# Issuing the scratch stores of finished chunks from ScalarE instead of SyncE

**Profiler page.** The page is one execution under the profiler, slowest core; times in us unless marked ns, Lnnn a source line. Parts: engine busy times, 40 slices in busy tenths (PEclk is TensorE's granted clock), DMA queues, the critical chain, the costliest instruction groups (busy, mean ns, idle before and its releaser), DMA issues.

```text
span 1167.7 us, 14280 instructions; the slowest of 8 cores (1155.5 to 1167.7 us)
## 1 busy us (share of the span) xinstructions
PE 741.0 (63%) x6058; PEld 277.0 (24%) x6058; DVE 832.5 (71%) x487; ACT 752.8 (64%) x834; POOL 70.4 (6%) x52
## 2 busy tenths in 40 slices
PE   3565666666565556665666566664899999777500
PEld 0111111111111111111111111111456666631100
DVE  1666687677776777777767777778999998469800
ACT  3767777777777777777777777777688887300000
POOL 3000000000000000000000000000333331000000
PEclk8657666656666665556666656666799999987755
DMA  9999999999999999999999999999989991799999
GB/s 285 342 341 341 342 338 345 340 341 342 338 340 338 341 338 341 346 343 336 342 343 343 345 342 342 343 330 343 317 277 320 330 305 42 262 296 318 361 356 335
DMA packets 35486, 379.69 MB, mean 325 GB/s; under 512 B 4256, under 2 KB 4576, under 8 KB 6496
## 3 DMA queue, kind: packets, MB, share of 16 engines
q1 hardware_dynamic: 30240, 345.09, 87.3%
q10 hardware_dynamic: 4608, 33.56, 8.1%
q0 software_dynamic: 576, 0.15, 0.1%
HBM read 326.35 MB, written 52.43 MB: 324 GB/s over the span
## 4 chain that ended last, share of the span: by engine, by line
DMA 55%; DVE 18%; PE 13%; ACT 8%; issue 1%; SPq 0%; DVEq 0%
DMA ring<-in_x 47%; ACT ring L412 5%; DVE x L560 5%; DVE ring L702 4%; PE ps L843 4%; DMA area<-in_x 4%; DMA out<-ring 3%; PE ps L896 3%; DVE ring L818 2%; PE ps L916 1%; DMA ring<-x_scratch 1%; DVE area L685 1%; ACT ps L398 1%; DVE area L686 1%; DVE area L688 1%
## 5 line engine op out<-in xcount | busy, mean ns | idle before, releaser
L560 DVE TENSOR_REDUCE x<-ring 128x1 f32<-128x4096 f32 x98 | 432.9, 4420 | 181.3 <-ACT ring L412 181.3
L843 PE MATMUL ps<-ring,spare 128*32 128x512 f32 x1600 | 332.3, 969 | 158.8 <-DMA ring<-in_x 158.8
L412 ACT ACTIVATE ring<-ring,x 128x4096 f32<-128x4096 f32 x98 | 363.5, 3709 | 3.2
L398 ACT ACTIVATE ps<-ps 128x512 f32<-128x512 f32 x128 | 74.4, 581 | 132.2 <-PE ps L843 132.0
L560 DVE TENSOR_REDUCE x<-area 128x1 f32<-128x4096 f32 x27 | 119.2, 4420 | 46.1 <-ACT area L412 46.0
L865 PE MATMUL ps<-spare 128*128 128x1 f32 x256 | 62.9, 315 | 112.4 <-ACT ps L398 112.4
L843 PEld LDWEIGHTS ps<-ring,spare 128*32 128x32 f32 x1600 | 65.2, 145 | 272.9 <-issue 246.3
L865 PEld LDWEIGHTS ps<-spare 128*128 128x128 f32 x256 | 51.9, 253 | 320.2 <-ACT ps L398 320.2
L843 PE MATMUL ps<-area,spare 128*32 128x512 f32 x448 | 93.5, 978 | 44.1 <-DMA area<-in_x 43.9
L896 PE MATMUL ps<-area,spare 128*64 128x512 bf16 x768 | 98.7, 394 | 10.3 <-DVE area L695 6.0
L412 ACT ACTIVATE area<-area,x 128x4096 f32<-128x4096 f32 x27 | 100.1, 3709 | 0.9
(11 more groups left out here) (161 smaller groups left out, 421.5 us busy)
## 6 DMA issues: line engine op xcount, KB each, us to landing
ring<-in_x SPq DMA_DIRECT2D x98, 2048.0 KB, 42.0
area<-in_x SPq DMA_DIRECT2D x27, 2048.0 KB, 42.1
ring<-in_xo SPq DMA_DIRECT2D x32, 1024.0 KB, 10.5
out<-ring ACTq DMA_DIRECT2D x23, 1024.0 KB, 31.8
x_scratch<-ring SPq DMA_DIRECT2D x18, 1024.0 KB, 13.1
ring<-x_scratch SPq DMA_DIRECT2D x9, 1024.0 KB, 18.0
area<-x_scratch SPq DMA_DIRECT2D x8, 1024.0 KB, 7.8
out<-area ACTq DMA_DIRECT2D x8, 1024.0 KB, 40.8
```

Of the source, the lines that this page charges most:

```text
L398: act.activation(bank(n % 3), bank(n % 3), ACT.Identity, accum_out=partial_sums[:, n:n + 1]).then_inc(group_partial_sums_done, 1)
L412: act.activation(gslot(n % NGS), gslot(n % NGS), ACT.Square, bias=st(1, n), accum_out=last_squares[:, 4 * (n - LT):4 * (n - LT) + 1] if n ...
L560: nc.vector.tensor_reduce(most, gslot(n % NGS), AXX, ALU.max).then_inc(largest_square_done, 1)
L843: last = mm(bank(n % 3)[32 * g:32 * g + 32, :], negm_s, gslot(n % NGS)[:, j * HW:(j + 1) * HW], start=(j < 4), stop=(j >= 4))
```

**Starting point.**

| | before |
|---|---|
| median of 3 runs | 1169.39 us |
| profiled execution, its own time | 1169.47 us |
| its span, slowest core (core 2) | 1167.7 us |
| spans of the 8 cores | 1155.5 to 1167.7 us |
| PE / DVE / ACT / POOL busy, share of the span | 63% / 71% / 64% / 6% |
| issue to landing, loads of chunks (32) | 10.5 us median |
| issue to landing, stores to scratch (18) | 13.1 us median |

**Task.**

```python
def _gn(v, G=16, eps=1e-5):                      # v: (8, 32, 512, 512) f32
    g = v.reshape(B_, G, C_ // G, H_, W_)
    m = jnp.mean(g, axis=(2, 3, 4), keepdims=True)
    s = jnp.var(g, axis=(2, 3, 4), keepdims=True)
    return ((g - m) / jnp.sqrt(s + eps)).reshape(v.shape)

# layer 0: q(t) = clip(round(t * 127 / max|t|), -127, 127), one scale per tensor
x = x + (conv3x3(q(_gn(x)), q(weight)) * (sx * sw / 127**2) + bias)
# layer 1: low modes of rfft2 are mixed over channels by R, the others are zero
x = x + irfft2(scatter(einsum('ijab,ejab->eiab', R, rfft2(_gn(x))[low modes])))
```

**Patch.** ScalarE issues the store of chunk t on its own DMA queue, behind its wait for x1 of that chunk and the first of its two copies of turned blocks, and ahead of the sum of squares. SyncE issues no store any more: for each of the 18 chunks it waits until the store has landed and the transposes and the squares are done, and issues the load of the slot's next chunk.

```diff
-            for t in range(KEPT + 1):
-                if t < KEPT:
-                    sp.wait_ge(x1_half_done, 2 * t + 2)
-                    sp.dma_start(x1[t], xslot(t % XS)).then_inc(chunk_stored[t % XS], 16)
-                if t:
-                    sp.wait_ge(chunk_stored[(t - 1) % XS], ((t - 1) // XS + 1) * 16)
-                    sp.wait_ge(x1_transposed, 2 * t)
-                    sp.wait_ge(x1_squares_done, t)
-                    load(t + XS - 1)
+            for t in range(KEPT):
+                sp.wait_ge(chunk_stored[t % XS], (t // XS + 1) * 16)
+                sp.wait_ge(x1_transposed, 2 * t + 2)
+                sp.wait_ge(x1_squares_done, t + 1)
+                load(t + XS)
...
             def squared(t):
                 act.wait_ge(x1_half_done, 2 * t + 2)
+                if t < KEPT:
+                    act.dma_start(x1[t], xslot(t % XS)).then_inc(chunk_stored[t % XS], 16)
                 act.activation(square_scrap, xslot(t % XS), ACT.Square, bias=qtab[:, 3:4],
                                accum_out=square_sums[:, t:t + 1]).then_inc(x1_squares_done, 1)
```

**Effect.** Change in run time: +0.39%.

With the change the kernel takes 1173.22 us (median of 8 runs, 1170.54 to 1177.14) against 1169.38 us (8 runs of the kernel before, 1166.53 to 1170.38): a ratio of 1.0039, 95% interval 1.0025 to 1.0053, so about 4 us slower. The profiled execution took 1174.8 us, its slowest core (core 3) a span of 1172.7 us, against 1167.7 us before (core 2).

A forecast was written before the change was run, and what follows sets the result against it. The prediction took TensorE to pace the convolution stage and DMA to limit the output. From 1169.4 us it took 1.4 us for earlier loads, added 0 us for ScalarE's issues: 1168.0 us, 8 times in 10 between 1164.0 and 1173.0 us.

The forecast's parts named there:

- TensorE paces the stage at 5.14 us a chunk: Convolution stage: TensorE runs back to back, 904.38 - 899.24 = 5.14 us a chunk, with ScalarE's copy in the same loop.
- SyncE's queue matters only through the time at which the last input chunks land: Convolution stage: SyncE is off the pacing path; its queue counts only through when the last input loads land.
- stores that leave earlier let the last loads land sooner: End of the convolution stage: last loads land some us sooner, removing TensorE's 1.36 us idle; all counted as gain.
- the row on a 4.40 us wait: Profile row: one late load makes GpSimd start 4.40 us after its chunk before; VectorE follows, TensorE idles 1.36 us.
- TensorE's late stop: Near the last chunks: TensorE idles 1.36 us behind a late load, the only such stop reaching it; counted as gain.
- ScalarE's 18 issues at 0 us: ScalarE, between second copy and transposes: each added issue, 0.34 us at the median, fits in 0.47 us of slack: 0 us.
- Its way to a slower time: ScalarE's issues stall or drain its pipeline: 0.3 us beyond slack in 18 chunks, 5 us, giving 1174 us; slower 0.16.
- the spectral steps and the output stage move with the end of the stage: Behind the convolution stage: spectral steps and DMA-limited output shift as that stage's end shifts, moving the same bytes.

**Why the prediction was wrong.**

The main cause of the 4 us: TensorE's own instructions come from memory over the same DMA engines as the data, in blocks of 16 KB (about 256 instructions, about 7 to 9 us apart in this stage), and with the stores on a second queue, busy beside the first, the blocks come late: they landed 1.5 us ahead of their first matmul in place of 2.8 us, and TensorE's stops ended about 1.3 us behind a landing. TensorE then stands still in the middle of a group of matmuls, for 3.3 us a core in place of 0.3 us; the convolution stage grew from 161.5 to 166.1 us in the mean, and the span from 1161.7 to 1165.8 us. With all 18 issues left in place but the stores cut to 8 KB each, the idle time was 0, the stage 160.8 us, and the time 0.9989 of before (0.9979 to 0.9999).

The prediction forecast 1168.0 us, a gain of 1.4 us; 1173.2 us was measured, just outside its range of 1164 to 1173 us.

- It said that TensorE paces the stage at 5.14 us a chunk, back to back, with ScalarE in its loop. That held, and it is why TensorE has no slack and every stop of it is paid in full.
- It said that SyncE's queue matters only through the time at which the last input chunks land. This step failed, and with it the sum, which had no term for transfers that delay the instructions. What is queued on the DMA engines also decides when TensorE's next instructions arrive. The kernel before kept this small without meaning to: SyncE waited for an earlier store before it issued the next load, so that there was one data queue, with about three transfers under way (in 100 us 14 stores that landed after 13.0 us and 13 loads that landed after 9.0 us), against between six and seven after the change. A packet of instructions took 1.08 us before and 1.32 us after, and it started 3.5 us and 4.9 us behind the first matmul of the block before it.
- It said that stores that leave earlier let the last loads land sooner, for 1.36 us. The mechanism was right: GpSimd waited for a load 0.4 times a core in place of 1.5, and on the slowest core not once (three times before, as in the row on a 4.40 us wait that the prediction rests on). The DMA engines moved 326 GB/s in place of 312 between 830 and 930 us, mean of the cores. TensorE's late stop, 1.36 us on the slowest core and 0.67 us on core 4 before, is on no core after the change; since the other six never had it, the term is 0.25 us in the mean over the cores. The gain was buried under the stops.
- It priced ScalarE's 18 issues at 0 us. That held: 0.33 us each, at most 0.36 us, beside a copy that runs 1.02 us, with the next instruction starting 0.92 us behind the copy as before. Its way to a slower time, issues that stall or drain ScalarE, gave 1174 us, nearly the right time, by luck: what it rests on did not occur.
- It said that the spectral steps and the output stage move with the end of the stage. They changed by +0.6 and -0.8 us in the mean, which nearly cancel.

Was it the second queue, or only more transfers under way? With all transfers on one queue, as many under way and the loads four chunks later, TensorE stood idle after issue for 1.5 us a core, lost 2.6 us at block ends, and a block took 1.09 us; with the stores on the second queue and the loads at the same points, 3.7 us, 5.9 us and 1.41 us, on the same chip. Most of the stops come from the second queue. The time was no better with one queue (1.0043 against 1.0039 of the kernel before), since with one queue TensorE lost 4.1 us a core away from block ends, against 0.6 us with two, and GpSimd waited for a late load 6.1 times a core, against 0.5. The Trainium skill says in "DMA: Bandwidth & Descriptors", section "Queues, rings and completion order", that each DMA engine goes round the queues that have work for it, a packet at a time, where a packet is a group of typically 9 to 17 descriptors. By that rule a block of instructions has one data queue to take turns with before the change and two after it. The traces agree as to direction: a block started 1.4 us later (4.9 against 3.5 us behind the first matmul of the block before), and took 1.32 against 1.08 us. How much of the later start is the turn of a second queue and how much the fuller engines, they do not tell: on one chip it was 4.4 us with one deep queue and 4.8 us with two. The section "Issuing engines are not separate DMA queues" of the same page says that issuing from several engines "will only save the time on the sequencer it takes to initiate the DMA"; here ScalarE's and SyncE's transfers shared the engines at 39.6% and 59.3% of their time, and beyond the saved waiting of SyncE the second queue had a price.

The stage grew by 4.6 us and the recorded stops by 3.1 us in the mean. The rest lies at the same places: counted from the start of one matmul to the next, each of the 36 recorded stops cost 0.2 to 0.4 us more than the idle time that the trace gives, and shorter stops at other blocks are not recorded at all. Together TensorE lost 5.7 us a core at block ends after the change and 0.6 us before, and under 0.6 us elsewhere in the stage either way.

One thing stays open. 18 tiny issues added to the kernel before gave 1.0026 with an interval from 0.9996 to 1.0055, on a chip that was slower as a whole. Its stage of 164.2 us has late loads (3.1 a core) and 1.8 us a core lost at block ends beside them; whether the tiny issues caused either is not shown, as the unchanged kernel was not profiled on that chip.

**What to carry to other kernels.**

Where TensorE is full and runs many small matmuls, its instruction stream is itself a DMA client: a program of 12,116 instructions is 0.78 MB, and each block of 16 KB has to arrive every few us. Before a second data queue is put to work beside a busy one in such a stage, look for idle time of TensorE that ends in "issue" in the middle of a group, always at the same places of the program, and weigh it against the wait that the second queue saves; a wait of the issuing engine that nobody else waits for is worth nothing. A change that keeps all instructions and all waits but takes away the bytes tells the two kinds of cost apart in one run.

**What the runs showed of the hardware.**

- All 157 stops of TensorE after "issue" in this stage, over 8 traces of 8 cores, fall on 17 places of the program, 125 to 127 matmuls with their weight loads apart, matching the 16 KB packets on the instruction queue. With the change they lasted up to 1.4 us on the slowest core and 2.1 us on core 6.
- A stop ended 0.6 to 1.6 us after the block's packet had landed, with a median of 1.34 us in the trace after. Without the stores' bytes the blocks landed 4.9 us ahead of their first matmul and there were no stops.
- An instruction packet took 1.05 to 1.09 us in every trace with one data queue in work or the second one nearly empty, and 1.32 to 1.41 us with two, both in pieces of 8 KB; with pieces of 4 KB on the second it took 1.17 us, and the stops were longer still (5.8 us a core).
- How busy the DMA engines are does not alone set the stops: between 830 and 930 us they were busy for 94% before the change (0.3 us of stops a core) and 99% after it (3.3 us), but for 99% with one deep queue (1.5 us) and 98% with two queues and later loads (3.7 us), means over the cores.
- An issue of a 1 MB store from ScalarE took 0.33 us at the median and 0.36 us at most, where the same store from SyncE took 0.59 us at the median and up to 1.50 us in the kernel before (0.32 us and up to 1.82 us with the stores issued early).
- With the stores' rows cut from 8 KB to 4 KB the DMA engines moved 279 GB/s between 830 and 930 us, and 325 GB/s with whole rows on two queues on the same chip; they were busy for 99% and 98% (means over the cores).
